# Attention with one-bank maxima, the products of both passes taken by turns, and each head's stacked rows filled up to 62 and 64

**Trace summary.** How to read it: one execution, slowest core, us unless ns; L and a number is a source line. 1 busy time by engine, 2 the same in 40 slices (tenths; PEclk the granted TensorE clock), 3 DMA queues, 4 the chain that set the end, 5 groups by cost and what they waited for, 6 DMA issues and landing times. The chain is left out here.

```text
span 1909.0 us, 27540 instructions
## 1 busy us (share of the span) xinstructions
PE 1522.3 (80%) x8876; PEld 1117.5 (59%) x8876; DVE 988.5 (52%) x2066; ACT 747.4 (39%) x1167; POOL 507.8 (27%) x492
## 2 busy tenths in 40 slices
PE   4589944899999876899478999457788887978996
PEld 4579933445454355899467898333344332767995
DVE  4655544444443256645466645446756661655553
ACT  2334421343433433344343444214645554533441
POOL 2531333111121025213454212321221210551133
PEclk9689976687897776899687999867989997878998
DMA  5234427223250022344232243262250500422443
GB/s 171 91 97 155 136 86 133 57 56 80 34 112 2 1 91 94 101 150 138 87 122 74 86 153 125 57 135 57 57 110 3 111 2 9 134 76 70 157 138 105
DMA packets 111272, 174.35 MB, mean 91 GB/s; under 512 B 18145, under 2 KB 78833, under 8 KB 111137
## 3 DMA queue, kind: packets, MB, share of 16 engines
q1 hardware_dynamic: 89792, 117.50, 21.3%
q0 software_dynamic: 21344, 55.08, 11.4%
HBM read 100.56 MB, written 71.30 MB: 90 GB/s over the span
## 5 line engine op out<-in xcount | busy, mean ns | idle before, releaser
L1389 ACT ACTIVATE a_probs<-pair_b 128x1024 f32<-128x1024 f32 (+3 forms) x256 | 220.6, 862 | 239.3 <-PE pair_b L1233 140.1
L408 POOL DMA_INDIRECT f_arena<-sorted_y,f_y_idx x128 | 123.1, 961 | 364.1 <-issue 190.6
L1468 DVE TENSOR_REDUCE a_neg_max<-pair_a 128x2 f32<-128x1024 f32 (+3 forms) x134 | 135.9, 1014 | 89.5 <-PE pair_a L1216 61.6
L396 POOL DMA_INDIRECT sorted_x<-rows,f_idx x128 | 127.8, 999 | 181.5 <-DVE f_idx L768 146.1
L1229 PE MATMUL pair_b<-a_q_stack,a_k_stack 50*128 50x512 f32 (+4 forms) x512 | 125.8, 487 | 52.0 <-ACT a_probs L1389 41.9
L1468 DVE TENSOR_REDUCE a_neg_max<-pair_b 128x2 f32<-128x1024 f32 (+3 forms) x122 | 124.3, 1019 | 76.0 <-PE pair_b L1216 52.3
L68 PE MATMUL pair_a<-f_ws_hi,f_hid_hi 128*128 128x256 f32 x288 | 91.5, 318 | 65.6 <-DVE x L835 29.7
L1247 PE MATMUL bank<-a_probs,a_v_one 128*32 128x512 f32 (+3 forms) x1024 | 142.4, 635 | 0.9
L68 PE MATMUL pair_b<-f_wr_hi,f_xt_hi 128*128 x384 | 138.4, 360 | 0.0
L632 ACT ACTIVATE f_hid_hi<-f_hid 128x512 fp32r<-128x512 f32 x72 | 45.5, 631 | 223.5 <-DVE f_hid L817 223.5
L68 PE MATMUL pair_b<-x_hi,f_ws_hi 128*128 128x512 f32 x288 | 131.1, 455 | 0.0
(11 more groups left out here) (241 smaller groups left out, 3617.2 us busy)
## 6 DMA issues: line engine op xcount, KB each, us to landing
f_arena<-sorted_x SPq DMA_DIRECT2D x192, 128.0 KB, 2.1
sorted_y<-f_hid SPq DMA_DIRECT2D x96, 256.0 KB, 2.1
f_arena<-in_routed SPq DMA_DIRECT2D x32, 608.0 KB, 3.8
a_q_stack<-qk_halves SPq DMA_DIRECT2D x96, 128.0 KB, 4.3
a_k_stack<-qk_halves POOLq DMA_DIRECT2D x96, 128.0 KB, 6.3
sorted_x<-zero SPq DMA_DIRECT2D x64, 128.0 KB, 1.7
f_arena<-in_shared SPq DMA_DIRECT2D x18, 384.0 KB, 3.5
qk_halves<-a_qk_hi SPq DMA_DIRECT2D x16, 256.0 KB, 2.0
```

Of the source, the lines that this page charges most:

```text
L396: pool.indirect_dma_start(out=sh.sorted_x[k // HB], out_offset=bass.IndirectOffsetOnAxis(ap=idx[:, s, k:k + 1], axis=0), in_=sh.rows[:, c ...
L408: pool.indirect_dma_start(out=got[:, k % GOT, s], out_offset=None, in_=sh.sorted_y[h], in_offset=bass.IndirectOffsetOnAxis(ap=y_idx[:, s, ...
L1389: act.activation(probs[:, u % PROBS, :, lo:S], ps_scores[:, :, lo:S], ACT.Exp, scale=float(HD) ** -0.5).then_inc(b_taken, 1)
L1468: dve.tensor_reduce(out, slots[unit % 2][:, :, 0:k_end(q)], AX.X, ALU.max, negate=True).then_inc(a_taken, 1)
```

**Starting point.**

- time, median of 3: 1903.79 us (1903.51 to 1907.38)
- profiled execution: time, span: 1910.8 us, 1909.0 us
- PE, PEld busy: 1522.3 us (80%), 1117.5 us (59%)
- DVE, ACT, POOL busy: 988.5 us (52%), 747.4 us (39%), 507.8 us (27%)
- mean granted TensorE clock: 0.843 of full speed
- exponentials (L1389), 256: 220.6 us busy, 239.3 us idle before them

**Reference program.**

```python
x = x + 0.5 * _L0_ffn_ref(_layernorm(x), ...)
x = x + _L0_attn_ref(_layernorm(x), ...)   # ALiBi bias, causal mask
x = x + 0.5 * _L0_ffn_ref(_layernorm(x), ...)
x = x + 0.5 * _L1_ffn_ref(_layernorm(x), ...)
x = x + _L1_attn_ref(_layernorm(x), ...)   # no mask, low-rank updates of the weights
x = x + 0.5 * _L1_ffn_ref(_layernorm(x), ...)

# attention, per head
scores = jnp.einsum('bhqd,bhkd->bhqk', q, k) / jnp.sqrt(HD)    # + bias, causal in layer 0
attn = jax.nn.softmax(scores, axis=-1)
ctx = jnp.einsum('bhqk,bhkd->bhqd', attn, v)
```

**Patch.** Maximum units become one bank each (one head instead of two), on the two banks of `pair_a`; `pair_b` becomes two double-bank buffers for the second pass. Projections, v and output units are halved to one bank, in slots of their own. Within a slot the products of the two passes are taken by turns on the two halves of the partitions, and the masks follow all four. The maximum rows of the stacks move to partitions 62 and 63 (126 and 127), and the rows below them that hold nothing are set to zero by GpSimd at the start of each phase. The stacks are filled by DMA directly from q and k in SBUF (with the projections' columns in another order), without the copy in DRAM.

```diff
-PROJECT_SLOTS = (8, 16)
-V_SLOT = 24
-OUT_SLOT = 7
+PROJECT_SLOTS = (8, 10, 16, 18)
+V_SLOTS = (24, 26)
+OUT_SLOTS = (7, 9)
...
-    max_at = bias_at + (2 if causal else 0)
+    max_at = 64 - 2
     K_MAX, K_ALL = max_at, max_at + 2
...
-        slots = [sh.pair_a, sh.pair_b[0]]
-        ps_scores = sh.pair_b[1]
+        banks = [sh.pair_a[:, 0], sh.pair_a[:, 1]]
+        ps_scores = sh.pair_b
...
-        def stack_halves(eng, which, b, mt):
-
-            eng.wait_ge(qk_lo_made, 2 * (KT * b + mt) + which + 1)
-            n = KT * b + mt
-            for s, src in enumerate((qk_hi, qk_lo)):
-                eng.dma_start(halves[which, mt, s], src[:, which, mt].bitcast(F32)).then_inc(written[which], 16)
-            eng.wait_ge(written[which], 32 * (n + 1))
-            order = ((1, 0, 0), (0, 0, 1))[which]
-            for half in range(2):
-                for part in range(3):
-                    at = 64 * half + HD * part
-                    src = halves[which, mt, order[part]][64 * half:64 * (half + 1)].rearrange("(c r) s -> r c s", r=HD)
-                    eng.dma_start(stack[which][at:at + HD, b % 2, G * mt:G * (mt + 1)].bitcast(F32),
-                                  src).then_inc(stacked[which][mt], 16)
+        def stack_rows(eng, which, b, mt):
+
+            parts = ((1, 2), (0, 1))[which], ((0,), (2,))[which]
+            made = 2 * (KT * b + mt) + which + 1
+            for src, done, to in ((qk_hi, qk_hi_made, parts[0]), (qk_lo, qk_lo_made, parts[1])):
+                eng.wait_ge(done, made)
+                for half in range(2):
+                    for part in to:
+                        at = 64 * half + HD * part
+                        eng.dma_start(stack[which][at:at + HD, b % 2, G * mt:G * (mt + 1)].bitcast(F32),
+                                      src[64 * half:64 * (half + 1), which, mt].bitcast(F32)
+                                      ).then_inc(stacked[which][mt], 16)
...
+                def set_rows(par):
+
+                    for which in range(2):
+                        pool.memset(stack[which][:, par].bitcast(F32), 0.0).then_inc(cleared, 1)
+                    pool.wait_ge(cleared, 2 * (par + 1))
...
+                def max_scores(unit, m, n, half):
 
                     b, g, q, pair = m // G, m % G, n // 2, n % 2
...
                     out = use(unit)
                     end = k_end(q)
...
+                    rows = slice(64 * half, 64 * half + K_MAX)
+                    return pe.matmul(out[:, 0:end], stack[0][rows, b % 2, 2 * g + pair, q * P:(q + 1) * P],
+                                     stack[1][rows, b % 2, 2 * g + pair, 0:end], start=True, stop=not causal)
...
+                def scores_free(m, u):
+
                     if u == 0:
                         pe.wait_ge(max_stacked, 64 * (m + 1))
-                    if B_UNITS * m + u > 0:
-                        pe.wait_ge(b_taken, B_UNITS * m + u)
+                    if B_UNITS * m + u >= 2:
+                        pe.wait_ge(b_taken, B_UNITS * m + u - 1)
...
+                        scores_free(m, u)
                         if t < last_slot(b):
-                            assert unit == max_unit(b, t)
-                            max_scores(unit, G * b + (t + LAG) // 8 + 1, (t + LAG) % 8)
-                        scores(m, t % 8)
+
+                            m2, n = G * b + (t + LAG) // 8 + 1, (t + LAG) % 8
+                            max_rows(m2, n)
+                            first = max_scores(unit, m2, n, 0)
+                            scores(m, u, 1)
+                            both = scores(m, u, 0)
+                            second = max_scores(unit + 1, m2, n, 1)
+                            if causal:
+                                first = max_masked(unit, n)
+                                scores_masked(u, 1)
+                                both = scores_masked(u, 0)
+                                second = max_masked(unit + 1, n)
+                            first.then_inc(a_full, 1)
+                            both.then_inc(b_full, 1)
+                            second.then_inc(a_full, 1)
...
                 def take_max(unit, m, n):
                     q, pair = n // 2, n % 2
-                    dve.wait_ge(a_full, unit + 1)
-                    out = neg_max[:, m % 2, q].rearrange("p (h a) -> p a h", a=2)[:, pair]
-                    dve.tensor_reduce(out, slots[unit % 2][:, :, 0:k_end(q)], AX.X, ALU.max,
-                                      negate=True).then_inc(a_taken, 1)
+                    for half in range(2):
+                        j = 2 * half + pair
+                        dve.wait_ge(a_full, unit + half + 1)
+                        dve.tensor_reduce(neg_max[:, m % 2, q, j:j + 1], banks[(unit + half) % 2][:, 0:k_end(q)], AX.X,
+                                          ALU.max, negate=True).then_inc(a_taken, 1)
```

More of the change, by code:

```diff
@@ L1008, in attention_phase @@
         alibi_made = sem("alibi_made")
-        rows_set = sem("rows_set")
+        cleared = sem("cleared")
+        rows_set = [sem(f"rows_set{p}") for p in range(2)]
         mask_made = sem("mask_made")
@@ L1063, in max_unit, with others_at @@
[L1063 to L1071, removed]
+        def others_at(b, t):
+            if b > 0 and t in OUT_SLOTS:
+                return 1
+            return int(b < B - 1 and (t in PROJECT_SLOTS or t in V_SLOTS))
@@ L1073, in norms_before, with unit_at, out_unit, v_unit @@
+        def unit_at(b, t):
+            n = base
+            for c in range(b + 1):
+                for at in range(SLOTS if c < b else t):
+                    n += others_at(c, at) + (2 if at < last_slot(c) else 0)
+            return n
+        def out_unit(b, half):
+            return unit_at(b + 1, OUT_SLOTS[half]) if b < B - 1 else unit_at(B - 1, SLOTS) + half
+        def v_unit(b):
+            return unit_at(b - 1, V_SLOTS[1]) if b > 0 else before + 2 * KT + 1
         def norms_before(b, t):
@@ L1123, in _ @@
                             stack_max(G * b + g + 1)
+                        if b == 0 and g == 0:
+                            sp.wait_ge(cleared, 3)
                         if b < B - 1 and g < KT:
-                            stack_halves(sp, 0, b + 1, g)
+                            stack_rows(sp, 0, b + 1, g)
             @block.gpsimd
             def _(pool):
[L1130 to L1133, removed]
-                    if causal:
-                        row = 64 * half + bias_at
-                        pool.dma_start(stack[0][row:row + 2].rearrange("p a c s -> p (a c) s"),
-                                       dram["ones"].bitcast(F32R).unsqueeze(1).to_broadcast([2, 4 * G, S])).then_inc(rows_set, 16)
@@ L1138, in _ @@
[L1138 to L1142, removed]
+                def set_rows(par):
+                    for which in range(2):
+                        pool.memset(stack[which][:, par].bitcast(F32), 0.0).then_inc(cleared, 1)
+                    pool.wait_ge(cleared, 2 * (par + 1))
+                    ones = dram["ones"].bitcast(F32R).unsqueeze(1).to_broadcast([2, 2 * G, S])
+                    for half in range(2):
+                        row = 64 * half + max_at
+                        pool.dma_start(stack[1][row:row + 2, par], ones).then_inc(rows_set[par], 16)
+                        if causal:
+                            row = 64 * half + bias_at
+                            pool.dma_start(stack[0][row:row + 2, par], ones).then_inc(rows_set[par], 16)
+                    if causal:
+                        pool.wait_ge(alibi_made, 1)
+                        for half in range(2):
+                            for s, src in enumerate((alibi_hi, alibi_lo)):
@@ L1177, in use, with project @@
                         pe.wait_ge(a_taken, unit - 1)
-                    return slots[unit % 2]
-                def project(unit, b, mt):
+                    return banks[unit % 2]
+                def project(unit, b, n):
+                    mt, which = n // 2, n % 2
                     ln.made(pe, b)
@@ L1184, in project, with project_v @@
                     c = slice(mt * P, (mt + 1) * P)
-                    for which in range(2):
+                    for kt in range(KT):
+                        ins = split3(pe, out, wqk_hi[:, which, kt, c], wqk_lo[:, which, kt, c], x_hi[b % 2][:, kt],
+                                     x_lo[b % 2][:, kt], start=(kt == 0), stop=(kt == KT - 1))
+                    ins.then_inc(a_full, 1)
+                def project_v(unit, b, half):
+                    out = use(unit)
+                    for q in range(2):
+                        t = slice((2 * half + q) * P, (2 * half + q + 1) * P)
@@ L1189, in project @@
                     ins.then_inc(a_full, 1)
[L1191 to L1200, removed]
@@ L1202, in max_scores, with max_rows @@
-                def max_scores(unit, m, n):
+                def max_rows(m, n):
+                    if n == 0 and m % G % 2 == 0:
+                        for which in range(2):
```

(104 more changed lines are left out.)

116 lines of the change are left out of this document (53 added, 63 removed).

**Outcome.** New time over old: 1.0198, so slower.

The changed kernel took 1946.27 us (median; 1944.0 to 1946.97) where the kernel before took 1905.59 us beside it: a ratio of 1.0198, 95% interval 1.0153 to 1.0242. It is about 41 us slower.

What follows compares the result with a forecast made beforehand. It took the unmasked phase as bound by the single-buffer link, then VectorE, and the masked phase by busy TensorE. About 10 + 7 + 13 = 30 us less gave 1874 us, range 1835 to 1912 us.

Steps and rivals of the forecast that it cites:

- cutting the link between exponential and scores: Unmasked phase: two buffers end ScalarE's wait for TensorE's refill; 1.62 us a slot becomes 1.5 to 1.55, 9 to 15 us less.
- the way to the other side: Two banks: maxima wait for other units' copies; 0.2 us more in each of 256 slots ends about 1925 us; slower 0.19.
- fewer changes between half-height and full-height products: Masked phase, TensorE busy 57.77 of 60 us: products in a row, masks behind them, save 5 to 10 us.
- dropping the trip through DRAM: Start of each phase: without q and k's store and its wait, 6 to 10 us less each, partly given back to zeroing.

**Why the prediction was wrong.**

The prediction was 1874 us, 30 us less than before, with a range of 1835 to 1912 us; the kernel took 1946.27 us, about 41 us more. The main cause: the change takes banks from the maxima to give them to the second pass (the products for the exponentials). Before, maxima, projections, v and output had four banks (two double-bank buffers); after, they have two. With everything else of the change kept (the products of both passes by turns, halved reduces, stacked rows filled up, stacking without DRAM) and one buffer for the second pass, the kernel took 1959.69 us with two banks and 1854.63 us with four, beside 1902.11 us for the kernel before. The second buffer gave back about 13 us of these 105 us, a gain not clear of the noise. So all else in the change together was worth having; the exchange of banks turned it into a loss.

- The prediction held that cutting the link between exponential and scores would bring 9 to 15 us in the unmasked phase, at 1.5 to 1.55 us a slot (one unit of maxima and one of exponentials), because TensorE could refill one bank while VectorE reads the other. This is the step that failed: it took two banks to be enough. Where VectorE has nothing but its reduces, a pair of slots takes 3.29 and 3.30 us, 1.65 us a slot, as before. Where it also splits row maxima, a pair takes 3.67 against 3.27 us: the second pass stands in program order behind a maximum product that waits for its bank (0.83 us), so the exponentials wait for VectorE by way of TensorE. The main part of that phase (from its first exponential to the end of the last) got 29.3 us longer. The nine pairs of the latter kind in the first three batch elements make 3.6 us of it; more lies in the slots beside other units or other work on VectorE, and the last batch element got some 7 us shorter.
- The slots beside projections, v and output were left out of the sum; they stood only as the way to the other side, priced at 0.2 us a slot with 1925 us as the end. The direction of that sentence was right, and its size too small. Two slots of one batch element with a projection take 7.6 us with two banks and 5.1 us with four; the same two slots of the next batch element, with the same waits but no fall of the clock, take 6.1 us. So about 1.0 us comes with the waits and 1.5 us with the lower clock in the slot behind them. With the other units on two banks of their own and one buffer for the second pass the kernel still took 1923.82 us, so sharing banks with them accounts for about a third of the 105 us, all of it in the masked phase (main part 353.3 to 326.4 us; the unmasked one stayed at 336.3 and 336.8 us); most is the maxima's own.
- That a wait on TensorE costs more than its length was not in the prediction. In the main parts the changed kernel does not sit idle longer than the one with four banks (idle 56.1 and 52.6 us against 49.9 and 65.9 us, as span less busy time); its products take longer: 286.15 and 283.38 us busy against 244.90 and 235.46 us, at a granted clock of 0.86 and 0.90 against 0.92 and 0.98. The clock is one part of this. An estimate from these clocks and the main parts' lengths (342.2 and 336.0 us against 294.8 and 301.4 us) puts it at 24 and 28 us at most, of 47 and 35 us, had TensorE had work in all of the time at the lower clock. Another part is that a second maximum product held up at its bank runs alone, instead of beside a product on the other half of the partitions: in one such slot the four products took 1.0 us, against 0.74 us with four banks, at full clock in both. The parts were not measured apart.
- The Trainium skill, page "TensorE: Matmul & The Clock Gate", section "A second HAM failure mode: psum-queue depth-cycling", describes a kernel whose short idle times between groups of products, as it cycles through PSUM banks, make the clock swing between its two levels; the trace agrees, with lower granted clocks in both main parts with two banks than with four, and a mean of 0.66 in a slot behind such waits, though in the next batch element the same waits were followed by 1.00.
- The 12 slots of maxima ahead of the second pass had no term in the sum. They cost 7.4 and 4.8 us more (24.3 and 23.3 us), and are back at 17.3 and 19.6 us with four banks, so this too is the banks.
- For the masked phase 5 to 10 us were forecast from fewer changes between half-height and full-height products. A pair of slots without another unit did get shorter (2.91 against 3.08 us), and with the turns alone undone (one pass's products after the other's) the kernel took 1991.74 us, 45 us more. But the main part as a whole got 12.7 us longer; with four banks and one buffer it takes 294.8 us instead of 342.2 us, so this is the banks again.
- For the starts 6 to 10 us each were forecast from dropping the trip through DRAM. The masked phase's start fell by 9.6 us, as forecast. The unmasked one's grew by 1.9 us: the stacks' clearing on GpSimd held up VectorE there, and without the zero rows, and so without the clearing, this start takes 40.1 instead of 45.8 us. Against 43.9 us before, that is 3.8 us less, under what was forecast for it.

**What to carry to other kernels.**

Before giving a buffer to the stage that waits, ask which stage loses it and price that loss in the stretches where the losing stage is disturbed (a projection in the same bank, an engine busy with something else), not in the plain ones: here the second buffer for the exponentials earned some 13 us and the two banks that it took cost 105 us. Where an engine takes its work in program order, work with a free buffer still waits behind work without one. A short wait on TensorE can cost again after it has ended, when the products behind it run at the lower clock, as they did here in two of three like places; read the granted clock of the slot behind the wait, not only the idle time.

**What the runs showed of the hardware that was not expected.**

A tiny VectorE instruction (4 columns) in the unmasked phase's start took 4.21 us beside GpSimd's clearing of a stack; the same line took 0.17 us in the kernel before and without the fill. Timeline of the changed kernel:

```profile
1271.15 3.53 POOL L1130 MEMSET a_q_stack<- 128x4096 f32 x1
...
1273.95 4.21 DVE L119 TENSOR_SCALAR ln_u<-ln_u 128x4 f32<-128x4 f32 x1
...
1274.60 3.53 POOL L1130 MEMSET a_k_stack<- 128x4096 f32 x1
```

It ended at 1278.16 us, when the second clearing ended (1278.13 us). The two VectorE instructions just before it, a TENSOR_TENSOR and a SCALAR_TENSOR_TENSOR of the same 4 columns during the first clearing, took 0.16 us each, so it is not every instruction that is held.

The Trainium skill, page "SBUF — State Buffer", section "SBUF: two separate sides", states that VectorE, in some kinds of instruction, and GpSimd contend for one pair of ports that is locked for a whole instruction; the trace agrees with that for this one instruction, and beyond these three no run here shows which kinds are concerned.
